# Attention loop: value products and sums of a step next to each other on TensorE, three heads' scores in front of them and the fourth's behind

**Profiler page.** One profiled execution on the slowest core, in us unless ns is written; L12 is line 12 of the kernel. 1 busy time (PEld: TensorE's weight loads), 2 busy tenths in 40 slices (PEclk: granted clock), 3 DMA queues, 4 the chain that ended last, 5 costly groups with the idle time before them and its releaser, 6 DMA issues. The chain is left out here.

```text
span 1287.0 us, 22309 instructions
## 1 busy us (share of the span) xinstructions
PE 1137.9 (88%) x6906; PEld 597.3 (46%) x6906; DVE 933.7 (73%) x1666; ACT 567.4 (44%) x1068; POOL 361.2 (28%) x392
## 2 busy tenths in 40 slices
PE   1999977999998999899999999936989898899896
PEld 1777762333232232233323223215766676677674
DVE  6555566897878876598778887536787877877763
ACT  3122211555665566445655556612334524524532
POOL 4000003000653323100155323301522533443343
PEclk9999995999999999899999999978999999999998
DMA  7323248320224301132023431024001200100000
GB/s 269 115 108 112 80 150 180 73 75 1 57 58 101 96 19 38 42 75 58 10 60 68 101 75 36 19 81 147 10 1 33 67 1 33 35 30 0 17 17 33
DMA packets 48624, 83.08 MB, mean 65 GB/s; under 512 B 4226, under 2 KB 26498, under 8 KB 48386
## 3 DMA queue, kind: packets, MB, share of 16 engines
q1 hardware_dynamic: 36452, 50.66, 14.1%
q0 software_dynamic: 7888, 21.11, 6.0%
q10 hardware_dynamic: 4176, 9.97, 2.2%
HBM read 57.86 MB, written 23.86 MB: 63 GB/s over the span
## 5 line engine op out<-in xcount | busy, mean ns | idle before, releaser
L819 DVE TENSOR_REDUCE max_part<-mx_ps 128x1 f32<-128x512 f32 (+3 forms) x684 | 387.8, 599 | 127.6 <-PE mx_ps L880 66.6
L764 ACT ACTIVATE prob<-sc_ps 128x512 f32<-128x512 f32 (+3 forms) x640 | 305.9, 533 | 254.8 <-PE sc_ps L944 142.5
L880 PE MATMUL mx_ps<-k_st,q_st 96*128 96x512 f16 (+3 forms) x684 | 238.5, 365 | 29.8 <-DVE max_part L819 16.4
L1405 DVE SCALAR_TENSOR_TENSOR gu<-d_ps,sc,gu 128x512 f32<-128x512 f32 x264 | 192.2, 748 | 78.1 <-PE d_ps L1559 76.2
L880 PEld LDWEIGHTS mx_ps<-k_st,q_st 96*128 96x128 f16 x684 | 63.6, 98 | 302.6 <-DVE max_part L819 237.2
L944 PE MATMUL sc_ps<-q_st,k_st 97*128 97x512 f16 (+3 forms) x640 | 182.6, 351 | 9.3 <-issue 3.2
L963 PE MATMUL y_ps<-prob,v_g 128*32 128x512 f32 (+3 forms) x1280 | 151.8, 546 | 0.8 <-ACT y L753 0.5
L975 PE MATMUL sum_ps<-prob,ones 128*32 128x512 f32 (+3 forms) x1280 | 150.3, 541 | 0.0
L1255 ACT ACTIVATE gu<-a_ps,sc 128x512 f32<-128x512 f32 x88 | 60.6, 688 | 159.4 <-PE a_ps L1559 134.1
L1558 PE MATMUL d_ps<-h_hi_c,w_gu 128*128 128x512 f32 x264 | 110.6, 419 | 21.5 <-DVE gu L1405 21.5
L1559 PE MATMUL d_ps<-h_lo_c,w_gu 128*128 128x512 f32 x264 | 104.8, 397 | 0.0
(11 more groups left out here) (166 smaller groups left out, 1700.5 us busy)
## 6 DMA issues: line engine op xcount, KB each, us to landing
packed<-in_packed POOLq DMA_DIRECT2D x48, 176.0 KB, 2.6
qk_parts<-qs SPq DMA_DIRECT2D x32, 256.0 KB, 2.1
mod_w<-in_wmod ACTq DMA_DIRECT2D x6, 1024.0 KB, 6.8
k_st<-qk_parts SPq DMA_DIRECT2D x12, 512.0 KB, 5.0
q_st<-qk_parts SPq DMA_DIRECT2D x12, 512.0 KB, 5.0
v_g<-v_rows SPq DMA_DIRECT2D x5, 1024.0 KB, 5.7
xs<-in_x SPq DMA_DIRECT2D x4, 1024.0 KB, 6.8
v_rows<-vf SPq DMA_DIRECT2D x16, 256.0 KB, 2.1
```

The costliest lines, as they stand in the source:

```text
L764: nc.scalar.activation(prob[:, at % PR, j, lo(c, k):C], sc_ps[entry[0] % BR][:, lo(c, k):C], ACT.Exp).then_inc(prob_ready, 1)
L819: nc.vector.reduce_max(max_part[:, t * HG + j, b:b + 1], mx_ps[mx_bank[0] % XR][:, 0:bank_width(c, t, b)], X).then_inc(mx_free, 1)
L880: last = nc.tensor.matmul(mx_ps[bank][:, 0:w], q_st[s % 2][0:ROWM, j, q0:q0 + P], k_st[s % 2][0:ROWM, j, b * C:b * C + w], start=True, sto ...
L1405: nc.vector.scalar_tensor_tensor(out=gu[:, o % 2, s, :], in0=d_ps[n % DB][:, :], scalar=sc_gu[:, s * IT + o, k:k + 1], in1=gu[:, o % 2, s, :],
```

**Starting point.**

- time, median of 3 runs: 1289.14 us (1287.8 to 1290.8)
- span of the profiled execution: 1287.0 us
- TensorE matmul busy: 1137.9 us (88%)
- VectorE busy: 933.7 us (73%)
- ScalarE busy: 567.4 us (44%)
- GpSimd busy: 361.2 us (28%)
- 200 to 870 us, about the attention: TensorE, VectorE, ScalarE busy: 620.81, 519.46, 361.28 us of 670

**Computes.**

```python
attn = jnp.einsum('bhqd,bhkd->bhqk', q, k) * scale
attn = jnp.where(causal, attn, -jnp.inf)
attn = jax.nn.softmax(attn, axis=-1)
y = jnp.einsum('bhqk,bhkd->bhqd', attn, v)
```

**Modification.** The order in which TensorE issues a step's work is changed; no instruction is added or removed, and the other engines' programs stay as they are.

```diff
                     scores(s, c, k, (0, 1))
-                    maxima(todo[cut[0]:cut[1]])
+                    maxima(todo[cut[0]:cut[2]])
+                    scores(s, c, k, (2,))
+                    maxima(todo[cut[2]:cut[3]])
                     if at:
                         products(at - 1)
-                    maxima(todo[cut[1]:cut[2]])
-                    scores(s, c, k, (2, 3))
-                    maxima(todo[cut[2]:cut[3]])
+                        sums(at - 1)
+                    scores(s, c, k, (3,))
                     for row in ROWS_AT[at]:
                         rows(*row)
-                    if at:
-                        sums(at - 1)
                     maxima(todo[cut[3]:cut[4]])
```

**Predicted.** TensorE was taken to bound the attention. From 1289 us, 32 us saved by joining the blocks and 16 us lost (12 to bank waits, 4 to bunched units) gave 1273 us, range 1257 to 1291.

**After the run.** Slower: a run takes 2.3% more time than it did.

| | before | changed |
|---|---|---|
| time, median | 1289.78 us | 1319.57 us (1318.71 to 1321.64) |
| ratio, 95% interval | | 1.023 (1.0213 to 1.0246) |
| span of the profiled execution | 1287.0 us | 1319.0 us |
| TensorE, VectorE, ScalarE busy | 1137.9, 933.7, 567.4 us | 1134.1, 924.2, 568.4 us |

The change costs 29.8 us. The same instructions run and each engine is about as long busy; the time came in as waits and as a lower clock. Most of it lies in attention: from its first block of products to its last the trace has 615.0 us before (226.78 to 841.80) and 642.8 us after (228.44 to 871.21), 27.8 us of the 32.0 us between the two profiled executions.

What follows compares the result with a forecast made beforehand.

Steps and rivals of the forecast that it cites:

- ScalarE has its scores early enough in either order: In attention, ScalarE gets its scores in time under both issue orders; no cost was entered in the sum.
- what the joint block saves: In each attention step, one excursion into 32-column strips instead of two saves TensorE an estimated 0.20 us.
- the entry and the filling of a second block: Per step: going into strips costs about 0.08 us, filling and draining about 0.12 us; the second block should save most.
- that gain taken for every step: Over 158 attention steps, 0.20 us a step was said to give 32 us.
- starved reductions: VectorE idles under the joint block, TensorE then waits for banks: 0.3 us in 42 steps, 12 us; bunched units maybe 4 more.
- The named way to lose: Joining saves only 13 us, starved reductions cost 33 us (0.5 us heavy steps, 0.1 others): about 1309 us; slower given 0.15.

**Why the prediction was wrong.**

I forecast 1273 us, with 32 us gained and 16 lost; the kernel took 1319.6 us against 1289.8.

**Main cause of the outcome.** In 16 of 160 steps TensorE puts row maxima (the row scores) into one of the three score banks, and ScalarE copies them out into `q_st`, 2.4 us each time. The new order lets TensorE come to the third score of the next step, which needs that bank, with no products or sums to do in between. It waited 25.2 us for these copies (1.3 us before). With the fourth head's scores and the row scores put back ahead of the joint block, the products and sums side by side, in those 16 steps alone, the waits fell to 2.4 us and the kernel took 1287.7 us: 31.9 us of the loss, more than all of it.

**The step that failed: "ScalarE has its scores early enough in either order".** It looked at the exponentials only. Those are indeed in time (the score matmuls wait 0.5 us for them, 2.1 us before; the weight loads of the products list 23.1 us in 80 places against 3.9 us in 10, but the product matmuls themselves only 0.7 us). But ScalarE has the row copies in the same queue, and they hold one of the three score banks for 2.4 us instead of an exponential's 0.6. What had covered them was the very block that the change took away from behind them. The code could have told: row scores take their turn in the three banks between the heads' scores, and the question for each was which TensorE work stands between it and the score three places on. The forecast's sum had no term for it. The Trainium skill's page "PSUM — Partial Sum Buffer", section "Engine vs sequencer instructions", says that ScalarE's queue is strictly first in, first out; the trace agrees, with the exponential whose scores TensorE had written from 367.30 us on standing behind four copies until 369.85 us.

**A cost that had no term: the clock.** Behind seven of the 16 waits for the copies the granted clock dipped. After the wait that ended at 369.88 us it was 0.56 for 3 us with TensorE busy, and that step took 5.42 us against 4.27 before. The lost clock, (1 - granted clock) x length summed over the traces from 205 us to the end of attention, doubled from 17 to 34 us, and fell to 20.5 with the 16 steps put right. So a stall of 1.7 us at this place cost more than 1.7 us.

**Right: what the joint block saves.** The prediction put it at 0.20 us a step, from the entry and the filling of a second block. The joint block lasts 1.86 us instead of twice 1.00, and the steps without listed waits and row scores became 0.24 us shorter (median of 96). The Trainium skill's page "TensorEngine Tiling (Array Packing)", section "Key Properties", says that changing the tiling mode drains TensorE; the trace fits this, as going into the strips costs 0.08 us over the usual spacing and half of these entries are gone; that the 0.08 us is a drain no run shows.

**Too large: that gain taken for every step.** The forecast multiplied it by 158 steps to 32 us. In the changed kernel only 96 of 159 step periods had neither a listed wait nor row scores, and they gave 22.6 us. With VectorE's reductions cut to 64 columns, and the 16 steps put right, the joint order gained 20.3 us.

**Right in kind, near in size: starved reductions.** VectorE ran dry under the joint block, for 1.22 us in one step with five units, and TensorE's listed waits for it rose from 16.4 to 26.1 us. The prediction had 16 us for this. Measured, the joint order with the 16 steps put right saves 2.1 us with full reductions (1289.8 to 1287.7) and 20.3 us with reductions of 64 columns (1263.4 to 1243.1), so VectorE takes back 18.2 us. The forecast of 16 us saved was thus off even without the copies, and nearly all of that by the size of the gain: 20.3 us instead of 32.

**The named way to lose was not the one that came.** For the case that the change loses, the prediction had joining save only 13 us and starved reductions cost 33 us. The listed waits for VectorE are as long with the 16 steps put right (26.0 us from 250 to 850 us) as in the change (24.0 us), while the time falls by 31.9 us; they can't be the reason that the change is slow.

What stays open: the fourth score and the row scores were moved together, so their shares of the 31.9 us are not measured. How much of that is clock and how much waiting is read from the traces only. Why the joint order lost some 8 us more in the 31 periods around the row scores than 0.23 us a step would have it gain, with short reductions, is not known.

**What to carry to other kernels.**

When work is regrouped on an in-order engine, list every reader of each rotating buffer, the rare ones with long service too, and ask what stands between its filling and the reuse of that buffer; 16 rare readers decided this change, not the 640 common ones. A block that is moved away was also a cover for something, and the price of uncovering it is paid by everything queued behind, needed or not. A gain per step is not the number of steps times that gain: here six in ten steps had neither a wait nor row scores and showed it whole.

**What the runs showed of the hardware.**

A single stall of TensorE of 1.65 us, in a stretch at full granted clock (2.4 GHz), was followed by 3 us at 0.56, nearly the lower level of 1.2 GHz. Seven of the 16 stalls for the copies had such a dip within 1.3 us of their end; the one that ended at 334.88 us had none. Of identical steps in the two rounds, one took 3.55 us and the other 5.01 us in the same trace (granted clock 0.73 in the 5 us around the latter). And the listed waits alone don't price a slow partner: cutting the reductions saved 26.4 us where the waits for them added up to 16.4 us. Of this 8.8 us came ahead of the loop's first block of products, where 44 units are worked off before the first step and where the granted clock was 0.50 from 210 to 220 us before, but 0.82 and 0.84 in the two halves of that stretch with short reductions.
